# Cross-attention with a ternary feed-forward: eight resident operand slots, and weight loads on GpSimd's queue

**Trace summary.** How to read it: one execution, slowest core, us unless ns; L and a number is a source line. 1 busy time by engine, 2 the same in 40 slices (tenths; PEclk the granted TensorE clock), 3 DMA queues, 4 the chain that set the end, 5 groups by cost and what they waited for, 6 DMA issues and landing times.

```text
span 154.8 us, 2109 instructions; the slowest of 8 cores (143.4 to 154.8 us)
## 1 busy us (share of the span) xinstructions
PE 121.7 (79%) x707; PEld 58.1 (38%) x707; DVE 107.7 (70%) x211; ACT 91.3 (59%) x132; POOL 68.5 (44%) x78
## 2 busy tenths in 40 slices
PE   6956999409968799918948996299799959798991
PEld 2514866305634314403413442135345324333450
DVE  3448999405598877823663989336999999899921
ACT  3853245950139695952943989046589791787540
POOL 4018207670044440079998003200899974208810
PEclk9999999955696859985796999858999999999998
DMA  3899985989629939969778336811112000000011
GB/s 39 240 305 313 288 272 115 214 176 252 154 82 210 281 100 305 304 219 251 154 237 226 139 115 166 291 41 60 52 38 68 4 0 2 0 0 2 0 68 68
DMA packets 10459, 22.64 MB, mean 146 GB/s; under 512 B 1368, under 2 KB 6200, under 8 KB 9424
## 3 DMA queue, kind: packets, MB, share of 16 engines
q1 hardware_dynamic: 10448, 22.51, 51.4%
HBM read 18.62 MB, written 3.67 MB: 144 GB/s over the span
## 4 chain that ended last, share of the span: by engine, by line
DVE 32%; PE 27%; DMA 25%; SPq 8%; issue 4%; ACT 1%; POOL 1%; ACTq 0%
DMA q_t<-q_parts_dram 12%; PE ps_a L450 8%; DVE neg_max L930 6%; DMA x_in<-in_x 5%; PE ps_o L501 5%; DMA q_t<-neg_rows 5%; SPq L288 4%; PE ps_b L485 4%; DVE sums_t L972 3%; DVE rot_b L901 3%; DMA k_parts_dram<-parts 3%; DVE tern L963 3%; PE ps_a L588 2%; PE ps_b L404 2%; SPq L280 2%
## 5 line engine op out<-in xcount | busy, mean ns | idle before, releaser
L930 DVE TENSOR_REDUCE neg_max<-ps_a 128x1 f32<-128x512 f32 x64 | 41.5, 685 | 31.0 <-PE ps_a L450 30.9
L759 ACT ACTIVATE weights<-ps_b 128x1024 f32<-128x1024 f32 x32 | 32.5, 1022 | 11.3 <-PE ps_b L485 10.8
L450 PE MATMUL ps_a<-k_t,q_t 96*128 96x512 bf16 x64 | 25.6, 471 | 12.1 <-DMA q_t<-q_parts_dram 10.9
L485 PE MATMUL ps_b<-q_t,k_t 104*128 104x256 bf16 x128 | 22.6, 308 | 7.2 <-DMA q_t<-neg_rows 6.5
L1147 POOL TENSOR_SCALAR w_raw<-w_raw,w_scale 128x1024 f32<-128x1024 f32 x16 | 18.9, 1179 | 20.7 <-DVE w_scale L956 20.7
L501 PE MATMUL ps_o<-weights,v 128*32 128x256 f32 x256 | 23.2, 438 | 0.1
L485 PEld LDWEIGHTS ps_b<-q_t,k_t 104*128 104x128 bf16 x128 | 12.6, 110 | 19.7 <-issue 8.2
L1157 POOL TENSOR_SCALAR tern<-w_raw 128x1024 bf16<-128x1024 f32 x16 | 16.9, 1055 | 1.8 <-POOL w_raw L1147 0.7
L450 PEld LDWEIGHTS ps_a<-k_t,q_t 96*128 96x128 bf16 x64 | 6.1, 108 | 24.6 <-DMA q_t<-q_parts_dram 11.9
L404 PE MATMUL ps_b<-tern 128*128 128x256 f32 x32 | 9.7, 442 | 0.0
L501 PEld LDWEIGHTS ps_o<-weights,v 128*32 128x32 f32 x256 | 6.2, 116 | 7.5 <-issue 5.6
(11 more groups left out here) (148 smaller groups left out, 190.0 us busy)
## 6 DMA issues: line engine op xcount, KB each, us to landing
w_raw<-in_w SPq DMA_DIRECT2D x7, 1024.0 KB, 9.4
k_parts_dram<-parts SPq DMA_DIRECT2D x4, 384.0 KB, 5.3
k_t<-k_parts_dram SPq DMA_DIRECT2D x8, 192.0 KB
tern<-in_wq SPq DMA_DIRECT2D x1, 1024.0 KB, 10.6
w_raw<-in_w SPq DMA_DIRECT2D x2, 512.0 KB, 7.5
k_t<-k_parts_dram SPq DMA_DIRECT2D x8, 128.0 KB
q_parts_dram<-parts SPq DMA_DIRECT2D x4, 192.0 KB, 4.9
q_t<-q_parts_dram SPq DMA_DIRECT2D x8, 96.0 KB
```

The costliest lines, as they stand in the source:

```text
L450: pe.matmul(ps_a[k % 2][:, :], q_t[0:ROWS, g % SLOTS, h, bass.ts(t, P)], k_t[0:ROWS, g % SLOTS, h, :], start=True, stop=True).then_inc(a_d ...
L485: mm = pe.matmul(ps_b[k % 2][:, bass.ts(h, QUERIES)], k_t[0:ROWS + MROWS, g % SLOTS, h, bass.ts(kt, P)], q_t[0:ROWS + MROWS, g % SLOTS, h, ...
L759: act.activation(weights[:, kt, :], ps_b[kt % 2][:, :], ACT.Exp, scale=SCALE).then_inc(exp_done, 1)
L930: dve.tensor_reduce(neg_max[:, g, n:n + 1], ps_a[k % 2][:, :], AX.X, ALU.max, negate=True).then_inc(a_taken, 1)
```

**Old kernel.**

| | before |
|---|---|
| time, median of 3 runs | 155.53 us (155.24 to 157.42) |
| span of the profiled execution, slowest core | 154.8 us (cores 143.4 to 154.8) |
| TensorE matmul busy | 121.7 us (79%) |
| VectorE busy | 107.7 us (70%) |
| ScalarE busy | 91.3 us (59%) |
| GpSimd busy | 68.5 us (44%) |
| DMA moved | 22.64 MB, mean 146 GB/s |
| chain that ended last, by engine | DVE 32%, PE 27%, DMA 25%, SyncE's issues 8% |

**Task.**

```python
# x (4, 512, 512), ctx (4, 512, 256), 32 heads of 16
q = rope(layernorm(x) @ Wq);  k = rope(ctx @ Wk);  v = ctx @ Wv
w = softmax(q @ k^T / sqrt(16))              # per head, 512 keys
x = x + (w @ v) @ Wout + bout
n = rms_norm(layernorm(x)) * gamma
h = gelu(bit_linear(n, w1))                  # w1 (2048, 512)
x = x + bit_linear(h, w2)                    # w2 (512, 2048)
# bit_linear: rows to 8-bit integers by their largest value,
# the weights to -1, 0, 1 by the mean of abs(w) over the whole matrix
```

**Patch.** All eight groups get a slot of their own (`SLOTS = GROUPS`), so loads of keys and queries wait for no slot, and each chunk's two groups are loaded right behind its store. The space comes from the rotation's buffers, which now lie in the second weight matrix behind its first load; later pieces of that matrix wait until all chunks are stored. The weight loads are issued by GpSimd. The copy of the maxima to four heads by DMA stays.

```diff
-SLOTS = 4
+SLOTS = GROUPS
...
-        rot = sb("rot", [P, 2, SPAN])
-        rot_b = sb("rot_b", [P, 2, SPAN])
-        parts = sb("parts", [P, 2, PARTS, SPAN], BF16)
...
-        rot_of = [rot[:, c % 2, :] for c in range(CH - 1)] + [Room(wout[:, :, :].rearrange("p c d -> p (c d)")).take(SPAN)]
+        roped = Room(w_raw[:, 1, W_LOADS[1][1]:])
+        rot = roped.take(3, SPAN)
+        rot_b = roped.take(2, SPAN)
+        parts = roped.take(2 * PARTS * SPAN // 2).bitcast(BF16).rearrange("p (u r t) -> p u r t", u=2, r=PARTS)
+        rot_of = [rot[:, (0, 1, 0, 2)[c], :] for c in range(CH)]
...
                 def load_keys(g):
-                    if g >= SLOTS:
-                        sp.wait_ge(b_done, KT * (g - SLOTS + 1))
                     sp.wait_ge(k_stored[g // 2], 16)
...
-                def load_w(m, c):
-                    cols = slice(W_LOADS[m][c], W_LOADS[m][c + 1])
-                    sp.dma_start(w_raw[:, m, cols], A["w"][:, m, cols]).then_inc(w_landed[m][c], 16)
...
                 sp.dma_start(wv, A["wv"]).then_inc(wv_landed, 16)
-                for c in range(2):
-                    load_w(0, c)
...
-                load_w(0, 2)
                 load_group(0)
                 load_group(1)
-                store_parts(1)
-                load_w(0, 3)
-                load_group(2)
-                store_parts(2)
-                load_w(0, 4)
-                load_group(3)
+                for c in range(1, CH - 1):
+                    store_parts(c)
+                    load_group(2 * c)
+                    load_group(2 * c + 1)
                 spread_max(1)
-                for c in range(2):
-                    load_w(1, c)
+                store_parts(CH - 1)
+                load_group(GROUPS - 2)
+                load_group(GROUPS - 1)
                 for g in range(1, GROUPS):
-                    if g < GROUPS - 3:
-                        load_keys(g + 3)
-                    if 3 <= g < GROUPS - 3:
-                        load_queries(g + 3)
                     if g < GROUPS - 1:
                         spread_max(g + 1)
-                    if g < 3:
-                        load_queries(g + 3)
-                    if g == 1:
-                        store_parts(3)
                     if g <= GROUPS - PAIRED:
                         store_out(g - 1)
-                    if g + 2 < len(W_LOADS[1]):
-                        load_w(1, g + 1)
...
             @block.gpsimd
+                def load_w(m, c):
+                    if (m, c) == (1, 1):
+                        for chunk in range(CH):
+                            pool.wait_ge(k_stored[chunk], 16)
+                            pool.wait_ge(q_stored[chunk], 16)
+                    cols = slice(W_LOADS[m][c], W_LOADS[m][c + 1])
+                    pool.dma_start(w_raw[:, m, cols], A["w"][:, m, cols]).then_inc(w_landed[m][c], 16)
...
                 for n in range(QT):
                     inverse_root(n)
+                for c in range(2):
+                    load_w(0, c)
...
                     low(c)
+                    if c == 1:
+                        for piece in range(2, len(W_LOADS[0]) - 1):
+                            load_w(0, piece)
+                    if c == 2:
+                        load_w(1, 0)
+                for piece in range(1, len(W_LOADS[1]) - 1):
+                    load_w(1, piece)
```

**Forecast.** TensorE was taken as bound by what SyncE's queue delivers, with 17.4 us of waits. 17.4 - 4 - 2.5 = 10.9 us at most would be saved, six were counted: 149.2 us, range 144.5 to 154.0.

**After the run.** Slower: a run takes 14.9% more time than it did.

The changed kernel took 178.06 us (median of 5 runs, 176.82 to 180.4), the kernel before 155.53: a ratio of 1.1485 (95% interval 1.133 to 1.164). It is 15% slower. The profiled execution has a span of 175.1 us; its eight cores lie between 167.5 and 175.1, those of the kernel before between 143.4 and 154.8, so all of them lost. In some executions some cores are granted a lower TensorE clock, and the ratios compare the executions that this disturbs least.

What follows compares the result with a forecast made beforehand.

Steps and rivals of the forecast that it cites:

- SyncE now stores chunk 3 right behind the first copy of maxima (54.10, 0.74 long): SyncE's queue: the store of chunk 3 follows the first copy of maxima, issued at 54.10 us and 0.74 us long.
- The second copy goes out at about 54.8 + 4.2 + 6.5 = 65.5 us: SyncE's queue: end of first copy, store until its load, two groups' loads; second copy at 65.5 us, not 61.81.
- an estimated 4 us of new wait: TensorE: new wait of 4 us because the second copy lands behind two groups' loads and beside weights.
- The 4.2: SyncE's queue: time from a store to the load behind it, 4.23 us by chunk 0.
- Such a load, issued at 75.43, needs 6.27 us while TensorE stands still: SyncE's queue before the change: a later group's queries, issued behind an earlier group's maxima, need 6.27 us with TensorE idle.
- Of the 10.9 us [of waits for queries] nearly all should go: TensorE between 33 and 135 us: nearly all of its 10.9 us of waits for a group's queries should go.
- The shorter stalls then carry through to the end: Rest of the kernel: shorter TensorE stalls save 10.9 us at most; six counted, with VectorE and GpSimd limiting next.
- The sum's last step: Taking the six us counted as gain off the time of the kernel before, which gave the forecast of 149.2 us.
- Weights that land later may hold ScalarE's sums for 2 to 3 us: ScalarE: its weight sums may wait 2 to 3 us for weights that land later; 2.5 us taken off the gain.
- strongest way to the other side: ScalarE waits before the first copy for weights starting 10 us later, queue stalls at group 2: about 158 us; slower: 0.09.

**Why the prediction was wrong.**

**The main cause.** The change is 15% slower, some 10 to 11% without the lower clock of its slowest core, because it puts the small copies of the maxima of groups 1 and 2 behind work of SyncE's queue that is needed much later: the stores of chunks 2 and 3, the wait for each store, and the loads of groups 4 to 7. The second copy was issued at 83.21 us instead of 61.81, and TensorE stood idle 9.7 and 13.1 us for the two. With only the order of the queue mended, all else as changed, the kernel took 1.0057 of the time before (0.996 to 1.016) instead of 1.1485. Shown by that run.

**What made it as large as it is.** Everything in front of the copies was slower than in the kernel before. The store of chunk 1 took 11.6 to 13.3 us until the load behind it on the eight cores, that of chunk 2 5.9 to 9.4. In the kernel before the store of chunk 1 took 5.5 to 7.9 (the timeline of SyncE's queue on its slowest core, the store and the load behind it):

```profile
33.19 0.42 SPq L261 DMA_DIRECT2D k_parts_dram<-parts  x1
...
39.54 1.25 SPq L280 DMA_DIRECT2D k_t<-k_parts_dram  x3
```

With the order left as it was, three other single cures each gave back about 14 us: 15/16 of the weight bytes left out (1.058), the weights back on SyncE's queue (1.062), the queries loaded without their leading repeat (1.054). The order gave back 22 us (differences of ratios times 156 us). Some 5 us of each of these are the lower clock of the changed kernel's slowest core, since the traces of these four kernels show a granted clock of at least 0.95 on every core between 105 and 140 us. Even so they add to far more than the whole loss, so these are not separate costs: all shorten the same chain. Once the order was mended, moving the weights back as well gave 1.0135 (1.002 to 1.025, no gain, but ScalarE then waited longer for them) and spreading the queries 0.982 (0.968 to 0.997; a gain of some 2% over the order alone is likely, but the intervals touch).

With the order mended the weights cost as much on GpSimd's queue (1.0057) as on SyncE's (1.0135, the intervals overlap): another issuing engine bought no time. This agrees with the Trainium skill, DMA: Bandwidth & Descriptors, which states in "Issuing engines are not separate DMA queues" that DMAs of all issuing engines run on the same 16 engines and interleave, and that another issuer saves only issue time.

In the changed kernel the store of chunk 2 had a tail of some 4 us in which 2.5 of 16 DMA engines' worth was busy and no weights ran; with the queries loaded without their leading repeat of 3, 2 and 1 copies the wait for this store fell from 7.6 to 4.6 us. This agrees with a rule of the Trainium skill, DMA: Bandwidth & Descriptors, "Rules for kernel authors", by which a leading repeat of c copies confines a DMA to at most c engines; which engine carried which packet no row here shows.

**Point by point.**

- "SyncE now stores chunk 3 right behind the first copy of maxima (54.10, 0.74 long)": here the forecast failed first. It saw that the store follows the first copy and kept that copy at its old time, but the diff puts the store of chunk 2 and the loads of groups 4 and 5 ahead of the first copy as well. It went out at 68.62, and TensorE waited 9.7 us for it, a wait that the forecast has nowhere.
- "The second copy goes out at about 54.8 + 4.2 + 6.5 = 65.5 us", for "an estimated 4 us of new wait": it went out at 83.21 and TensorE waited 13.1 us. Most of the 17.7 us between is price. From the store of chunk 1 at 34.35, three stores at 4.2, three times two groups at 6.5 and the first copy at 0.8 would end at 67.3, so the entries left out are worth only 1.8 us at the forecast's own prices. The stores took 12.3, 7.6 and 5.1 us, 12.3 more together, and the loads of the groups 3.6 more to issue. The 4.2 came from chunk 0; that of chunk 1 took 6.4 already in the kernel before. The copy itself, too, was priced low: its wait ended 12.8 us after its issue, in the kernel before 5.8. So the order put slow work on the path, and the price of that work is what the sum had most wrong; with the order mended the stores were as slow and the loss was gone.
- "Such a load, issued at 75.43, needs 6.27 us while TensorE stands still": of these 6.27 us TensorE was idle for 2.8. The forecast's sum goes by the waits of TensorE and not by this piece.
- "Of the 10.9 us [of waits for queries] nearly all should go": 6.2 of the 10.9 was the wait before the first group's logits at 35.07 us, for a load that no slot had held back. Within the loop there were 4.7 us for queries and 6.5 for maxima.
- "The shorter stalls then carry through to the end": they did, where they came. From the first of group 2's second products to the end the changed kernel needs 79.1 us, at a lower clock, and the kernel before 87.2. The sum's last step is a little off: 155.5 less six is 149.5, not 149.2.
- "Weights that land later may hold ScalarE's sums for 2 to 3 us": in the changed kernel ScalarE waited 3.0 us for a weight piece ahead of the first maxima, and this cost nothing: the first second-product began at 46.94 us, in the kernel before at 46.99. The forecast's strongest way to the other side was this wait; the side was right, the mechanism and the size (158 us) were not.

**Why the gain didn't come with the order mended either.** With that alone TensorE's waits for DMA within the loop (behind the first group's first product) did not go. They add to 4.5 to 11.1 us on seven of the eight cores, and in the kernel before to 5.7 to 11.5. On all seven the largest of those before 60 us is a wait of 3.8 to 5.7 us for queries, which ends between 53.8 and 57.7 us, behind the store of chunk 1. Core 5, the slowest, had 1.4 us of them, but its first group's load came late and began TensorE's logits at 44.92 us (33 to 36 on the other seven). On top of that comes a new wait on all cores: ScalarE, which sums weights between exponents, waits 2.8 to 6.0 us for the second weight matrix, and TensorE for the exponent behind (core 0: the waits of ScalarE, 48 to 110 us; then the timeline of TensorE):

```profile
ACT tern L684 <- DMA w_raw<-in_w: 6.0, 1, 6.0
...
81.89 1.08 PE L481 MATMUL ps_o<-weights,v 128*32 128x256 f32 x8 [5.88 <-ACT weights L739]
```

In the kernel before seven of the cores have no such wait. The rotation's buffers now lie where the later pieces of that matrix go, so they can't be loaded before the last chunk is stored: the first of them was issued at 68.0 to 74.5 us instead of 50.3 to 56.5. On the slowest core the slow stores and the weights that wait for them stand in the chain of waits one behind the other (start us, length, what):

```profile
55.90 8.53 DMA k_parts_dram<-w_raw
...
68.18 5.72 DMA q_parts_dram<-w_raw
...
74.47 8.30 DMA w_raw<-in_w
```

That these waits eat the gain is read from the traces; no run took them away alone. The wait for the weights is not all of it: with the queries spread as well, four cores have none, and TensorE still waits 4.7 to 12.8 us for DMA in the loop.

**What to carry to other kernels.**

A queue whose entries wait runs in order: before loads are moved early, go through its whole new list and ask of each small urgent transfer what now stands ahead of it, and which of that waits for something. Price each entry from rows of the stretch it moves to, not from a quiet one. Space freed by laying a buffer over another's room is paid for with a wait at that room: find who needs it next, and when.

**What the runs showed of the hardware.**

- A copy of 16 KB needed 12.71 us from issue to landing when two groups of loads stood ahead of it in its queue and 3 MB of weights ran beside it from another. With 15/16 of the weight bytes left out TensorE's wait for the same copy ended 6.1 us after its issue.
- With 2.5 of 16 engines' worth busy the core moved 0.23 MB between 57.2 and 61.2 us, 57 GB/s, behind loads of queries that lead with a repeat; the store waiting there, 384 KB, took 7.6 us until its load (5.9 to 9.4 on the eight cores). With the same bytes loaded without the repeat it took 4.6 (3.4 to 5.5).
- A store of 384 KB issued 2 to 5 us behind 2 MB of weights from GpSimd's queue took 11.6 to 13.3 us until its load on the eight cores of the changed kernel, and 6.4 to 8.5 with 15/16 of the weight bytes left out.
- TensorE at a granted clock of 0.77 and 0.81 between 96 and 137 us (two cores) needed 79.1 and 79.3 us for the rest of the changed kernel, at 0.92 to 0.98 (six cores) 73.4 to 76.1.
- The time between a store's issue and the load that waits for it was 3.6 us at best and 12.3 at worst within one execution of the changed kernel on its slowest core, for the same 384 KB.
